# A graph network kernel: the blocks of a first graph convolution summed partly in the main loop, the rest and the second convolution taken from the last tile back

### Which function is being tuned?

```python
h = relu(layernorm(x))
msg = relu(concat([h[src], edge_attr]) @ W_msg + b_msg)          # per edge
mean = segment_sum(msg, dst) / max(counts, 1)
u = concat([h, mean]) @ W_upd + b_upd
x = x + relu(layernorm(u) * gamma + beta + h)
h = relu(layernorm(x))
# two convolutions; src and dst hold the edges and one loop per node
def gcn_conv(h, W, b):
    z = h @ W
    dinv = rsqrt(deg)
    return segment_sum(z[src] * (dinv[src] * dinv[dst])[:, None], dst) + b
out = x + gcn_conv(relu(gcn_conv(h, W1, b1)), W2, b2)
```

### What does the change do?

Three bf16 parts of z and a column of ones stand in one tile, `parts0`, zeroed at the start. The degree pass multiplies with all its 49 columns, so beside the degree it sums the blocks of those tiles whose z has been split by then (the tiles up to three before the row's own); VectorE sums the three parts into `conv`, and splits each tile's z one iteration after it is made. After the loop one walk from the last tile to the first adds the remaining blocks of the first convolution and, from the same blocks in SBUF, the blocks to the right of the quad for the second convolution. A second walk, again from the last tile, adds the blocks up to the quad's end for the second convolution. The blocks are read in 24 loads of varying size into four rooms of SBUF, the first seven before the loop's last updates are done. The last row's store to DRAM goes, and the comparison of the samples at the start uses three buffers in place of two pairs. Some helpers and unchanged steps are left out below.

```diff
+    SPLIT = PARTS * HID
+    BAND = 3
...
-        parts_sb = sb("parts", [P, 2, NT, PARTS, HID], BF16)
-        parts = [parts_sb[:, v, :, :, :] for v in range(2)]
+        parts = [sb("parts0", [P, NT, SPLIT + 1], BF16), sb("parts1", [P, NT, SPLIT], BF16)]
+        z_rest = sb("z_rest", [P, HID])
...
+        rooms = [t.bitcast(FP8) for t in (spare[:, :], work[:, :], aggT[:, :], hT[:, :, :].rearrange("p n f -> p (n f)"))]
+        wanted = [(q, max(q * QT - BAND + 1, 0), NT) for q in reversed(range(QUADS))] + \
+                 [(q, 0, q * QT + QT) for q in reversed(range(QUADS))]
+        loads, room, at, begun = [], 0, 0, []
+        for n, (q, first, end) in enumerate(wanted):
+            size = QT * (end - first) * P
+            if at + size > rooms[room].shape[1]:
+                room, at = (room + 1) % len(rooms), 0
+            if at == 0:
+                begun.append((n, room))
+            of_before = [b for b, r in begun[:-1] if r == room]
+            freed = 0
+            if of_before:
+                turn = [b for b, r in begun].index(of_before[-1])
+                freed = begun[turn + 1][0]
+            loads.append((rooms[room][:, at:at + size], first, end, q, freed))
+            at += size
+        AT_ONCE = sum(freed == 0 for *_, freed in loads)
+        IN_ROOM = [sum(b <= n for b, r in begun) - 1 for n in range(AT_ONCE)]
+        block_in = [sem(f"blocks{n}_in") for n in range(len(loads))]
+        def load_blocks(sp, n):
+            place, first, end, q, freed = loads[n]
+            sp.dma_start(place.bitcast(U8).rearrange("p (t n) -> p t n", t=QT),
+                         adjacency[q * QT:(q + 1) * QT, :, first * P:end * P].rearrange("t p n -> p t n"))\
+              .then_inc(block_in[n], 16)
...
-                store_cells(NT - 1, 0)
-
-                sp.wait_ge(joined, (NT - 1) * NG + LG)
-                sp.wait_ge(cells_stored[0], 16 * (NT // 2 + 1))
-                sp.wait_ge(cells_stored[1], 16 * (NT // 2))
-                load_slot(sp, 0, 0).then_inc(slot_in[0], 16)
+                for n in sorted(range(AT_ONCE), key=lambda n: (IN_ROOM[n], loads[n][3])):
+                    for u in range(2):
+                        sp.wait_ge(cells_stored[u], 16 * (loads[n][3] * QT + QT) // 2)
+                    if IN_ROOM[n] == 1:
+                        sp.wait_ge(joined, (NT - 1) * NG + LG)
+                    if IN_ROOM[n] >= 2:
+                        sp.wait_ge(*step_of(u_act, U_ACT, NT - 1, 1))
+                    load_blocks(sp, n)
...
+                    dve.memset(parts[0][:, :, 0:SPLIT], 0.0)
+                    dve.memset(parts[0][:, :, SPLIT:SPLIT + 1], 1.0)
...
+                    for n in range(SAMPLES):
+                        at_least(dve, s_sum, n + 1 - LB)
+                        dve.tensor_scalar(less[:, n % LB, :], window_no, sample_f[:, n:n + 1], None, ALU.is_gt)\
+                           .then_inc(s_less, 1)
+                    dve.wait_ge(s_sum, SAMPLES)
...
-                        dve.tensor_scalar(ud[:, 0:1], upd[:, 400:401], 1.0, None, ALU.max).then_inc(deg_dve, 1)
+                        dve.tensor_scalar(ud[:, 0:1], upd[:, LOW + SPLIT:LOW + SPLIT + 1], 1.0, None, ALU.max)\
+                           .then_inc(deg_dve, 1)
...
+                        dve.tensor_reduce(column_of(conv, m), upd[:, LOW:LOW + SPLIT]
+                                          .rearrange("p (c f) -> p f c", c=PARTS), AX.X, ALU.add).then_inc(low_summed, 1)
...
+                def split_z(k, n, j):
+                    m = k - 3
+                    step = {(2, 0): 1, (2, 1): 2, (2, 2): 3, (3, 1): 4, (3, 2): 5}.get((n, j))
+                    if not step or not has_end(k):
+                        return
+                    z = column_of(z_sb, m)
+                    to = [parts[0][:, bass.ds(m, 1), c * HID:(c + 1) * HID].rearrange("p a f -> p (a f)")
+                          for c in range(PARTS)]
+                    dve.wait_ge(*step_of(u_dve, U_DVE, m, 12))
+                    if step > 1:
+                        dve.wait_ge(*step_of(z_steps, 4, m, step - 1))
+                    if step == 1:
+                        dve.tensor_copy(to[0], z).then_inc(z_steps, 1)
+                    if step == 2:
+                        dve.tensor_tensor(z_rest[:, :], z, to[0], ALU.subtract).then_inc(z_steps, 1)
+                    if step == 3:
+                        dve.tensor_copy(to[1], z_rest[:, :]).then_inc(z_steps, 1)
+                    if step == 4:
+                        dve.tensor_tensor(z_rest[:, :], z_rest[:, :], to[1], ALU.subtract).then_inc(z_steps, 1)
+                    if step == 5:
+                        dve.tensor_copy(to[2], z_rest[:, :]).then_inc(z_split, 1)
+                        dve.wait_ge(low_summed, m + 1)
+                        dve.sem_inc(stood, 1)
+                        dve.tensor_tensor(column_of(conv, m), column_of(conv, m), z, ALU.add)
...
+                        if not is_first(k, BAND + 1):
+                            pe.wait_ge(z_split, k - BAND)
                         pe.sem_inc(stood, 1)
                         in_tile = cells[:, 1 - q, :, :, :].rearrange("p a w d -> p a (w d)")
                         for a in range(NT):
-                            last = pe.matmul(upd[:, 400:401], in_tile[:, a, :], ones_b[:, :], start=a == 0,
-                                             stop=a == NT - 1)
+                            last = pe.matmul(upd[:, LOW:LOW + SPLIT + 1], in_tile[:, a, :], parts[0][:, a, :],
+                                             start=a == 0, stop=a == NT - 1)
...
+        STEPS = [(FULL, 1)] + [(q * QT, QT) for q in reversed(range(QUADS))]
+        def block_at(s, lower, t, a):
+            if s == 0:
+                return cells[:, 0, :, :, :].rearrange("p a w d -> p a (w d)")[:, a, :]
+            place, first, count = loads[s - 1 + (QUADS if lower else 0)][0:3]
+            return place.rearrange("p (t a n) -> p t a n", t=QT, n=P)[:, t, a - first, :]
...
+                for n in range(AT_ONCE, len(loads)):
+                    freed = loads[n][4]
+                    sp.wait_ge(uppers_done, min(freed, QUADS))
+                    if freed > QUADS:
+                        sp.wait_ge(lowers_done, freed - QUADS + 1)
+                    load_blocks(sp, n)
...
+                def upper_sums(s):
+                    first, tiles = STEPS[s]
+                    if s:
+                        pe.wait_ge(block_in[s - 1], 16)
+                    at_least(pe, sums_read, s - 1)
+                    for t in range(tiles):
+                        lo = max(first + t - BAND + 1, 0)
+                        for a in range(lo, NT):
+                            last = pe.matmul(bank[s % 2][:, t * SPLIT:(t + 1) * SPLIT], block_at(s, False, t, a),
+                                             parts[0][:, a, 0:SPLIT], start=a == lo, stop=a == NT - 1)
+                    last.then_inc(sums_done, 1)
+                def upper_rows(s):
+                    first, tiles = STEPS[s]
+                    pe.wait_ge(rows_split, s)
+                    at_least(pe, uppers_read, s - 2)
+                    for t in range(tiles):
+                        for a in range(first + tiles, NT):
+                            last = pe.matmul(bank[2 + s % 2][:, t * SPLIT:(t + 1) * SPLIT], block_at(s, False, t, a),
+                                             parts[1][:, a, :], start=a == first + tiles, stop=a == NT - 1)
+                    last.then_inc(uppers_done, 1)
+                def lower_rows(s):
+                    first, tiles = STEPS[s]
+                    pe.wait_ge(rows_split, len(STEPS))
+                    if s:
+                        pe.wait_ge(block_in[QUADS + s - 1], 16)
+                    at_least(pe, lowers_read, s - 1)
+                    for t in range(tiles):
+                        if t == tiles // 2 and s:
+                            turn_rows(s - 1)
+                        for a in reversed(range(first + tiles)):
+                            last = pe.matmul(bank[s % 2][:, t * SPLIT:(t + 1) * SPLIT], block_at(s, True, t, a),
+                                             parts[1][:, a, :], start=a == first + tiles - 1, stop=a == 0)
+                    last.then_inc(lowers_done, 1)
+                    if s:
+                        multiply(s - 1)
+                def turn_rows(s):
+                    pe.wait_ge(rows_ready, s + 1)
+                    at_least(pe, rows_copied, s)
+                    for t in range(STEPS[s][1]):
+                        last = pe.transpose(bank[4][0:HID, t * P:(t + 1) * P], row_sb[:, t, :], ident)
+                    last.then_inc(rows_turned, 1)
+                def multiply(s):
+                    pe.wait_ge(rows_copied, s + 1)
+                    at_least(pe, out_ready, s - 1)
+                    for t in range(STEPS[s][1]):
+                        last = pe.matmul(bank[5 + s % 2][:, t * D:(t + 1) * D], row_T[:, t * P:(t + 1) * P],
```

(133 more changed lines are left out.)

178 lines of the change are left out of this document (2 added, 176 removed).

### Where does the old version spend its time?

The page is one execution under the profiler, slowest core; times in us unless marked ns, Lnnn a source line. Parts: engine busy times, 40 slices in busy tenths (PEclk is TensorE's granted clock), DMA queues, the critical chain, the costliest instruction groups (busy, mean ns, idle before and its releaser), DMA issues. The chain is left out here.

```text
span 2306.6 us, 62931 instructions
## 1 busy us (share of the span) xinstructions
PE 1943.5 (84%) x17426; PEld 1479.5 (64%) x17426; DVE 1451.0 (63%) x7084; ACT 1041.7 (45%) x2435; POOL 1535.3 (67%) x1587
## 2 busy tenths in 40 slices
PE   4599888998988887898988988889888989875787
PEld 3277666666666665676666666666666667654776
DVE  5577666666666666666666666667666666753322
ACT  4065554554544554554554454445554445540000
POOL 2677777777777777777777777777777777740000
PEclk8799999989999999989989899999999989987888
DMA  6344444444444444444444444444444444427866
GB/s 188 98 144 136 129 123 125 128 133 120 128 132 117 132 128 124 130 115 132 129 132 120 121 133 122 133 119 132 129 116 132 129 124 129 132 89 309 347 246 261
DMA packets 238831, 331.29 MB, mean 144 GB/s; under 512 B 157187, under 2 KB 170752, under 8 KB 238393
## 3 DMA queue, kind: packets, MB, share of 16 engines
q1 hardware_dynamic: 186178, 222.13, 30.9%
q0 software_dynamic: 51008, 105.73, 17.1%
q10 hardware_dynamic: 1332, 0.48, 0.1%
HBM read 280.02 MB, written 48.15 MB: 142 GB/s over the span
## 5 line engine op out<-in xcount | busy, mean ns | idle before, releaser
L392 POOL DMA_INDIRECT work<-y_table,src_rows x1563 | 1518.3, 971 | 528.1 <-issue 467.9
L562 DVE TENSOR_SCALAR cell_hot<-cell_key,cell_of 128x392 bf16<-128x392 f16 x2352 | 646.3, 329 | 61.0 <-issue 37.5
L877 PE MATMUL bank<-work,wu_cat 128*128 128x512 f32 (+1 forms) x782 | 474.7, 691 | 213.9 <-DMA work<-y_table,src_rows 213.3
L758 ACT ACTIVATE cells<-cell_banks 128x784 fp8e4<-128x784 f32 x392 | 322.7, 823 | 616.8 <-PE cell_banks L886 603.4
L869 PEld LDWEIGHTS bank<-wm_bot,work 128*128 128x128 f32 x3126 | 461.0, 212 | 212.4 <-issue 212.4
L886 PE MATMUL cell_banks<-cell_hot,low_hot 128*128 128x392 bf16 x2352 | 490.2, 346 | 36.7 <-DVE low_hot L565 36.0
L565 DVE TENSOR_SCALAR low_hot<-iota_b,keys 128x128 bf16<-128x128 bf16 x2352 | 488.5, 278 | 0.0
L869 PE MATMUL bank<-wm_bot,work 128*128 128x128 f32 x3126 | 460.8, 296 | 0.0
L899 PEld LDWEIGHTS bank<-hot,msgs 128*128 128x128 f32 x3126 | 406.8, 194 | 37.6 <-DVE aggT L576 8.7
L744 ACT ACTIVATE msgs<-bank 128x512 f32<-128x512 f32 x391 | 233.3, 597 | 409.1 <-PE bank L877 400.6
L899 PE MATMUL bank<-hot,msgs 128*128 128x48 f32 x3126 | 393.8, 269 | 1.6 <-DVE aggT L576 1.4
(11 more groups left out here) (150 smaller groups left out, 1363.2 us busy)
## 6 DMA issues: line engine op xcount, KB each, us to landing
work<-in_edges_T SPq DMA_DIRECT2D x196, 512.0 KB
adjacency<-cells SPq DMA_DIRECT2D x49, 784.0 KB
work<-y_table,src_rows POOLq DMA_INDIRECT x1563
work<-adjacency SPq DMA_DIRECT2D x7, 3136.0 KB, 12.7
aggT<-adjacency SPq DMA_DIRECT2D x7, 3136.0 KB, 12.0
hT<-adjacency SPq DMA_DIRECT2D x5, 3136.0 KB, 13.5
keys<-fields SPq DMA_DIRECT2D x784, 4.5 KB
y_table<-work SPq DMA_DIRECT2D x7, 448.0 KB, 6.2
```

Source lines behind the costliest of these rows:

```text
L392: pool.indirect_dma_start(gathered[n][:, t, :], None, y_table[:, :], bass.IndirectOffsetOnAxis(ap=src_rows[:, q, n * GT + t:n * GT + t + 1 ...
L562: dve.tensor_scalar(cell_hot[:, w % HB, t, :], cell_key[:, :], cell_of[:, q, w, t:t + 1], None, ALU.is_equal)
L758: act.activation(cells[:, q, :, 2 * p:2 * p + 2, :].rearrange("p a w d -> p w a d"), pair.rearrange("p w (a d) -> p w a d", d=SUB), ACT.Co ...
L877: pe.matmul(pm[n % 2][:, 0:c * D], ident, gathered[n][:, 0:c, :].rearrange("p t f -> p (t f)"), start=False, stop=True).then_inc(joined, 1)
```

### How fast was the old version?

| | |
|---|---|
| median of three runs | 2310.44 us (2307.88 to 2313.64) |
| profiled execution, its own time | 2308.15 us |
| its span in the trace | 2306.6 us |
| TensorE, matmul busy | 1943.5 us (84%) |
| VectorE busy | 1451.0 us (63%) |
| GpSimd busy | 1535.3 us (67%) |
| first block product of the first convolution (L1110) | at 2097.3 us |
| first block product of the second convolution | at 2197.8 us |

### What happened to the run time?

Run time went down by 1.7%.

The changed kernel takes 2269.18 us (median of four runs, 2267.6 to 2275.58) against 2309.16 us for the kernel before (four runs). The ratio is 0.983, with a 95% interval of 0.9805 to 0.9854: about 40 us less, where 52 were forecast, and inside the forecast range. The profiled execution of the change took 2275.58 us, the longest of the four, and that of the kernel before 2308.15 us, so the two traces show some 33 of the 40 us.

The account below looks back on a forecast made before the run. The 209 us dense stage was taken as 145 us of TensorE products, 23 of turning and 41 of waits, mostly for blocks, falling to 155 us. Terms: 54 + 6 - 4 - 4 = 52 us off, so 2258 us, range 2236 to 2286.

Parts of the forecast that it names:

- the main term: Dense stage: 4802 block products fall to 3721, so their time on TensorE falls from 145 to 112 us.
- The other large term, waits for blocks: Dense stage: 41 us of waits, mostly for blocks; reads falling from 64 to 43 MB would hide behind products, 20 us exposed.
- The price of 30.2 ns per product: Dense stage: time of one block product on TensorE when the queue is full, taken from 47.3 us / 1568.
- The waits of 41 us: Dense stage: the part of 209 us beyond products and turning, put down mostly to waiting for blocks.
- VectorE's chain of ten steps: Dense stage, both ends: some ten dependent steps per quad outlast the products while few blocks are left; 20 us exposed.
- The loop was to cost 8 us: Main loop: 4 us for degree products with 49 columns, 4 us for VectorE's seven short added instructions per tile.
- the split of all of z: Start of the dense stage: 6.1 us of waiting for this split goes.
- The 49 columns: Main loop: a degree product takes 30.2 instead of 28.6 ns, 2401 times, costing 4 us.
- the strongest case against the change: Main loop: VectorE's additions delay the one-hots and all 59 us reach the path, giving 2313 us; slower overall had chance 0.03.

### Why the time fell by 40 us and not by 52

The main cause of the 40 us is the products that no longer run in the dense stage. With the 1081 products put back into the changed kernel, blocks and loads as they are, it took 2302.7 us instead of 2269.2: 33.5 us more, of which the traces show 24.7 us in the dense stage (202.3 against 177.6 us). The forecast of faster and its range held, and so did the main term's mechanism, time saved by products that are left out. The other large term, waits for blocks, rested on a wrong reading of the profile, and several terms had the wrong size. In the two traces the sum is 22 us for the products, 9 for idle time and 3 at the end of the loop, less 7 in the loop, and 5 at the start that no term foresaw: 33 us, where the medians have 40, as the change's profiled execution was its longest. That the time fell as near to the forecast as it did is in part luck, as the 5 us at the start made up for some of what the waits did not give.

**The products left out were to give 33 us by their own time: 22 us of that in the trace.** The price of 30.2 ns per product was a mean over stretches at different granted clocks, and the change does not keep that mix. In the changed kernel at a granted clock of 1.00, the level of 2.4 GHz, the windows view counts 86 products from 2168 to 2170 us and 165 to 2172 us, so 79 in the 2 us added, 25 ns each. Behind many of the gaps the clock is at 0.50, the level of 1.2 GHz: 53 products from 2161.7 to 2163.7 us and 103 to 2165.7 us, so 40 ns each. The stage's granted clock up to the last product is 0.89 before and 0.84 after, so the products that stay are dearer. TensorE's busy time fell from 158.5 to 136.1 us. Products that are not there also need no instructions. The stage's instructions come in pieces of 128 products, one packet of 16 KB each on an instruction queue of the DMA view: the changed kernel with all products brings in 40 of them, the changed kernel 31, with 3 us less of idle time.

**The waits of 41 us were put down mostly to blocks, and were to fall to 20 us: this is the step that failed.** A DMA share of 1.01 beside a TensorE that was busy for 14.9 of 20 us was read as "waiting for blocks". TensorE's idle time, the tail behind the last product included, was 51 us and not 41, as it was busy for 158.5 us and not for 168, and it fell to 41. The trace of before has 6.8 us of waits for blocks in the dense stage, and 27.4 us in which TensorE waits for nothing that the profile shows. These are waits for its own instructions. Four readings show it: 29 of the 30 in the two traces come inside runs of products, without any wait in the code; they are multiples of 128 products apart, to within four; they are missing in the second pass of a loop, with 402 GB/s of block loads under way; and with TensorE's loops of the kernel before written out, the pieces rise from 30 to 40, the waits from 27.4 to 41.4 us and the time by 11.4 us. Their length goes with the block loads: with a quarter of the block bytes the changed kernel has 9.8 us of them instead of 26.8, and takes 2240.3 us. The late part of the changed kernel's second walk, from 2226.5 us on and with little left to load, has none, though 6 pieces came in there. A gap can outlast its load: one of 2.7 us ended at 2116.0 us, some 2 us after the block load ahead of it had ended, with a DMA share of 0.24 over the gap. Which step of bringing in a piece is late stays open. So DMA engines at full share delayed TensorE, as the forecast said, but mainly through the instructions they bring and much less through the blocks.

**What the change did about these waits cancels out.** It reads fewer bytes, which makes them shorter: with half the bytes the kernel before took 19 us less, 12 of them in these waits. But it also writes out as straight code what two loops had held, and so brings in as many pieces for fewer products. The steps between were measured: 27.4 us of such waits before, 41.4 with its loops written out, 31.9 in the changed kernel with all products and its smaller traffic, 26.8 in the change. The gain expected from the smaller traffic was spent there. No run took the change with its walks in loops, so what that would give back is not shown.

**VectorE's chain of ten steps was to expose up to 20 us at both ends.** TensorE waited 3.0 us for it in the first walk and 1.3 us for ScalarE's copies in the second. The tail behind the last product is the same as before, 10.3 against 10.6 us. The chain was no danger. Its allowance of 20 us stands against 41 us of idle time that stayed for other reasons, most of it the waits for instructions and the tail.

**The loop was to cost 8 us, and the split of all of z was to give back 6.** Leaving the loop's part out of the change took 4 us off, with overlapping spreads. The 49 columns cost TensorE 3.3 us (70.8 us of degree products instead of 67.5), near the 4 us forecast. With the loop's part VectorE was busy for 40 us more (1339.7 against 1299.5 us between 130 and 2050 us), while its wait before the degree was 71.5 us in the changed kernel and 152.5 us before: the additions fit into what was waiting, and the strongest case against the change, 59 us on the path, did not come. The drain, from the loop's last gathered product to the first dense product, is 2.8 us shorter: the 6.1 us of waiting went, but the last tile's split now stands at the end of the update's chain.

**Not seen at all: the start is 5 us shorter.** The comparison of the samples at the start runs with three buffers that are handed over one by one, and not with pairs. The lines of TensorE's sums over the samples, before and after, show that the time went there (start of the first and the last); no run changed this alone:

```profile
L855 PE MATMUL cell_banks<-parts,ones_b x100: 327/328/531, 58.8 to 81.5; 125*1 125x392 bf16 x100
```

```profile
L903 PE MATMUL cell_banks<-spare,ones_b x100: 326/328/535, 58.5 to 76.6; 125*1 125x392 bf16 x100
```

The Trainium skill, "Runtime: NRT & Kernel Launch", section "Instruction fetch mechanics", says that an engine's instructions are refilled in blocks of 16 KiB, 256 instructions, over a DMA queue of the sequencer's own, and that the cost of crossing a block is mostly hidden. The size agrees with the traces here: 0.49 MB in 30 packets, and gaps at multiples of 128 pairs. "Mostly hidden" agrees with the late second walk of the changed kernel, where the 6 crossings show no gap; beside block loads at about 400 GB/s the crossings cost up to 3.4 us each. The same section says that a taken branch can force a fetch, and that this is one reason why kernels prefer full unrolling; in this stage the unrolled loops were 11.4 us slower than the loops.

### What carries over to other kernels?

- A DMA share near 1 beside an idle TensorE does not say that it waits for data. Look for where the gap lies: at the code's wait, or inside a run of products. If it is inside, and at even distances, the instruction stream is the thing to make shorter or to keep apart from heavy loads.
- Taking products out of a long straight stretch saves their instructions too; writing out a loop whose second pass brought nothing in can give this back. Count the pieces on the instruction queue before and after.
- A mean price per product holds only at the same mix of clocks; take the price at full clock and at half, and ask which stretches the change leaves.

### What did the runs show of the hardware?

Two things were not expected. A second pass of a loop of 588 products showed no gap inside a row and, by the count of pieces, brought nothing in, with block loads at 402 GB/s around it. And behind many of the gaps of 2 us and more the clock stayed at its lower level, 1.2 GHz, for some us, which the windows view of the changed kernel shows in steps of 2 us (the columns are stretch, length, busy time and instructions of TensorE's products and weight loads and of three other engines, granted clock, DMA share, GB/s):

```profile
2122.00:2124.00 2.00, 1.84 (x73) 1.73 (x69) 1.76 (x9) 0.00 (x0) 0.00 (x0) 1.00 1.03 425
2124.00:2126.00 2.00, 0.02 (x1) 0.02 (x2) 0.07 (x1) 0.00 (x0) 0.00 (x0) 1.00 1.03 419
2126.00:2128.00 2.00, 2.00 (x55) 2.00 (x56) 0.00 (x0) 0.00 (x0) 0.00 (x0) 0.57 1.01 420
2128.00:2130.00 2.00, 2.00 (x59) 2.00 (x57) 0.85 (x4) 0.00 (x0) 0.00 (x0) 0.57 1.03 426
...
2168.00:2170.00 2.00, 2.00 (x86) 2.00 (x82) 0.00 (x0) 0.00 (x0) 0.00 (x0) 1.00 0.83 248
```

After the gap at 2124 us, windows of 2 us count 55 and 59 products, at a mean of 0.57 of the full 2.4 GHz; at 2168 us, at full clock, 86 (a window also counts the few that reach over its edges). So a gap of 2 us can cost more than its length. Not every gap does: in the kernel before, behind one of 3.2 us that ended at 2127.5 us, the window from 2128 to 2131 us counts 117 products at a granted clock of 1.00; what tells the two apart is open. In the main loop the granted clock was 0.95 with the degree pass of 49 columns and 0.93 with one column, in four traces each, and TensorE was busy for 31 to 43 us less; why is open.
